# A fused cross-attention and ternary FFN block: low halves of operand sums moved up, first FFN rows one slot earlier, a ternary step moved into the FFN

### What is the reference?

```python
# x, ctx: (8, 1024, 512) f32; all weights f32
x = x + tanh(g_xattn) * attention(layernorm(x), ctx, ctx, w_q, w_k, w_v)   # causal over 1024 keys, head 512
x = x + tanh(g_ffn) * ffn(layernorm(x))
# ffn(x) = gelu(x @ T(W1).T + b1) @ T(W2).T + b2,  W1: (2048, 512), W2: (512, 2048)
# T(w): -1, 0 or 1 = clip(round(w / mean|w|), -1, 1)
```

### What does the change do?

The low half of the context sums is taken right behind the row statistics instead of behind the row normalization. The FFN's first rows start in slot 57 instead of 58, so that six of them are still done ahead of slot 63, and the third quarter's lower half moves up on GpSimd and ScalarE; for this the first tiles are read into other buffers, one slot earlier. The ternary step of slot 60 goes, so that four steps (it was three) stand in the FFN's first three units, two of them in unit 0, with three buffers for their chunks instead of one. In slot 5 the plain V product stands ahead of products 1 and 2 of the first pair.

```diff
-                  **{t: "T" for t in (29, 30, 31, 37, 38, 39, 45, 46, 53, 54, 55, 56, 60)}}
+                  **{t: "T" for t in (29, 30, 31, 37, 38, 39, 45, 46, 53, 54, 55, 56)}}
-        W_LATE = 3
+        W_LATE = 4
+        LATE_UNIT = {0: (0, 1), 1: (2,), 2: (3,)}
+
+        def w_late_at(j):
+
+            return (p32[:, :], p_s[:, 0].rearrange("p a s -> p (a s)").bitcast(F32),
+                    p_s[:, 1].rearrange("p a s -> p (a s)").bitcast(F32))[j % 3]
-        FIRST_Y = NT - 6
+        FIRST_Y = NT - 7
-            return x_ring[:, 4 + i] if g % 3 == 2 else x2_in[:, g % 3 * GT + i]
+            return x_ring[:, 4 + i] if g % 3 == 2 else x2_in[:, (i, (6, 4, 7, 5)[i])[g % 3]]
-            return X2_SPARE if e == 0 else x_ring[:, e - 1]
+            return (X2_SPARE, g32[:, 1], x_ring[:, 0], x_ring[:, 1])[e]
...
# SyncE, chunks of the late ternary steps
-            def load_late(n):
-                sp.wait_ge(w_ternary, n)
+            def load_late(j):
+                n = NW - W_LATE + j
+                if j == 0:
+                    sp.wait_ge(p_split, NT)
+                elif j < 3:
+                    sp.wait_ge(p_turned[0], p_turned_by(0, NT - 2))
+                    sp.wait_ge(p_turned[1], p_turned_by(0, NT - 1))
+                else:
+                    sp.wait_ge(w_ternary, NW - W_LATE + 1)
...
# SyncE, a slot: the first tiles one slot earlier
-                if last and t == NT - 7:
+                if last and t == NT - 8:
                     sp.wait_ge(s_mm, NT - TB)
                     for i in range(8):
                         sp.wait_ge(x2_stored[i], 2 * 16)
-                if last and NT - 7 <= t < NT - 3:
-                    load_first(t - NT + 7)
+                    load_first(0)
+                if last and t in (NT - 7, NT - 6, NT - 5):
+                    load_first(t - NT + 8)
+                if last and t == NT - 4:
+                    sp.wait_ge(sums_split, NP)
+                    load_second(0)
+                    load_second(2)
                 if last and t == NT - 3:
                     sp.wait_ge(vp_mm[3], NP)
-                    sp.wait_ge(sums_split, NP)
-                    load_group(1)
+                    load_second(1)
+                    load_second(3)
                 if last and t in (FIRST_Y + 3, FIRST_Y + 5):
                     turn_y((t - FIRST_Y - 3) // 2)
...
# SyncE behind the slots
             load_group(2)
-            sp.wait_ge(p_split, NT)
-            load_late(NW - 3)
+            for j in range(3):
+                load_late(j)
...
# GpSimd behind the slots
             last_sum(0)
+            y_lower(2)
             for U in range(NU):
...
-                if U == 0:
-                    y_lower(2)
...
# ScalarE, end of a slot
-                if last and t in (FIRST_Y + 2, FIRST_Y + 4):
+                if last and t in (FIRST_Y + 2, FIRST_Y + 4, FIRST_Y + 6):
                     y_upper((t - FIRST_Y) // 2 - 1)
# ScalarE, units
-                if U == 0:
-                    y_upper(2)
...
# VectorE, a slot
                     ln_variance(k, rk)
+                if pre is not None:
+                    ctx_parts_lower(pre)
                 if y_row is not None:
                     y_stats(y_row)
...
                 if norm:
                     ln_rows(k, rk, src, s + LN_LEAD >= 2)
-                if pre is not None:
-                    ctx_parts_lower(pre)
...
# VectorE, a ternary step
+                if n == NW - W_LATE:
+                    dve.wait_ge(x2_biased, 2)
...
# VectorE, units
-                if U < W_LATE:
-                    ternary(None, NW - W_LATE + U, p32[:, :], w_late, 16 * (U + 1))
+                for j in LATE_UNIT.get(U, ()):
+                    ternary(None, NW - W_LATE + j, w_late_at(j), w_late[j % 3], 16 * (j // 3 + 1))
...
# TensorE, a slot
+                if t == PRE_AT:
+                    v_product(it, s)
                 if pre is not None:
                     v_pre(pre)
...
-                if t + 1 < TB:
+                if t + 1 < TB and t != PRE_AT:
                     v_product(it, s)
```

More of the change, by code:

```diff
@@ L188, in gated_block @@
         w_loaded = [sem(f"w_loaded{i}") for i in range(WR)]
-        w_late = sem("w_late")
+        w_late = [sem(f"w_late{i}") for i in range(3)]
         w_summed, w_total, w_total_all, w_thresh = sem("w_summed"), sem("w_total"), sem("w_total_all"), sem("w_thresh")
@@ L369, in load_weights, with load_second @@
                 sp.dma_start(w_in[:, m % WR], src[:, k * WCH:(k + 1) * WCH]).then_inc(w_loaded[m % WR], 16)
-            def load_late(n):
-                sp.wait_ge(w_ternary, n)
+            def load_late(j):
[7 more added lines that the diff above has]
+                    sp.wait_ge(w_ternary, NW - W_LATE + 1)
                 src, _, k = W_CHUNKS[n]
-                sp.dma_start(p32[:, :], src[:, k * WCH:(k + 1) * WCH]).then_inc(w_late, 16)
+                sp.dma_start(w_late_at(j), src[:, k * WCH:(k + 1) * WCH]).then_inc(w_late[j % 3], 16)
             def load_first(e):
                 i = TILE[e]
-                if e:
-                    sp.wait_ge(x2_stored[e - 1], 16 * (NT // 8 + 1))
+                if e == 1:
+                    sp.wait_ge(w_ternary, NW - W_LATE)
+                if e >= 2:
+                    sp.wait_ge(x2_stored[e - 2], 16 * (NT // 8 + 1))
                 sp.dma_start(x2_first(e), out_tiles[i]).then_inc(x2_loaded[i], 16)
+            def load_second(i):
+                sp.dma_start(x2_at(1, i), out_tiles[GT + i]).then_inc(x2_loaded[GT + i], 16)
             def load_group(g):
@@ L500, in _ @@
                     if g == 0:
-                        load_late(NW - 2)
+                        load_late(3)
                     turn_y(2 * g + 3)
-                    if g == 0:
-                        load_late(NW - 1)
                 for i in range(GT):
@@ L586, in y_scale @@
             def y_scale(e):
-                r = e % 2
+                r = (e + 1) % 2
                 pool.wait_ge(y_var, e + 1)
@@ L1270, in y_stats @@
             def y_stats(e):
-                r, g, i = e % 2, e // GT, TILE[e % GT]
+                r, g, i = (e + 1) % 2, e // GT, TILE[e % GT]
                 dve.wait_ge(x2_loaded[g % 3 * GT + i], g // 3 * 16 + 16)
@@ L1282, in y_normal @@
             def y_normal(e):
-                r, q = e % 2, e // 2
+                r, q = (e + 1) % 2, e // 2
                 slots = (2, 4) if e % 2 == 0 else (0, 2)
```

### What does the profiler show before the change?

How to read it: one execution, slowest core, us unless ns; L and a number is a source line. 1 busy time by engine, 2 the same in 40 slices (tenths; PEclk the granted TensorE clock), 3 DMA queues, 4 the chain that set the end, 5 groups by cost and what they waited for, 6 DMA issues and landing times.

```text
span 1604.7 us, 27825 instructions
## 1 busy us (share of the span) xinstructions
PE 1559.4 (97%) x10528; PEld 1027.8 (64%) x10528; DVE 1178.0 (73%) x1996; ACT 878.5 (55%) x1589; POOL 592.5 (37%) x585
## 2 busy tenths in 40 slices
PE   8999999999999999997999999999999999999998
PEld 4556666666666666663666666666666666666665
DVE  7767778788888888886786676767676677667654
ACT  2344555544444444442666666666666666666664
POOL 4423323332423333232453453445344443345320
PEclk9999999999999999998999999999999999999999
DMA  7536767756455555545333342223223423224110
GB/s 210 138 93 156 186 138 189 148 136 152 129 145 127 148 128 137 122 107 125 97 91 65 71 99 76 76 47 99 77 76 57 89 82 85 75 56 99 50 50 27
DMA packets 310997, 170.92 MB, mean 107 GB/s; under 512 B 268544, under 2 KB 268560, under 8 KB 310608
## 3 DMA queue, kind: packets, MB, share of 16 engines
q1 hardware_dynamic: 309392, 166.52, 42.9%
q10 hardware_dynamic: 1296, 2.36, 0.4%
q0 software_dynamic: 176, 0.27, 0.1%
HBM read 70.53 MB, written 33.55 MB: 65 GB/s over the span
## 4 chain that ended last, share of the span: by engine, by line
PE 74%; DVE 15%; issue 5%; ACT 4%; DMA 1%; SPq 1%; POOL 0%; DVEq 0%; ACTq 0%
PE s_ps L1528 13%; PE e_ps L1528 13%; PE t_ps L1470 7%; PE v_ps L1470 7%; PE o_ps L1470 7%; PE s_ps L1664 7%; PE o_ps L1709 6%; PE t_ps L1623 5%; PE e_ps L1566 4%; PE m_ps L1470 3%; DVE ctx_s L945 2%; DVE negmax L1165 1%; DVE v_work L1031 1%; DVE x_ring L1229 1%; DVE xn_both L1103 1%
## 5 line engine op out<-in xcount | busy, mean ns | idle before, releaser
L1320 DVE SCALAR_TENSOR_TENSOR v_s<-xnT,sc,v_s 128x512 f16<-128x512 f32 x256 | 239.5, 956 | 105.5 <-ACT v_s L870 105.4
L863 ACT ACTIVATE xnT<-tT,b_s 128x256 f32<-128x256 f32 x384 | 174.2, 501 | 181.8 <-DVE tT L1308 63.8
L1528 PE MATMUL s_ps<-raw,v_s 128*128 128x512 f16 x1024 | 262.8, 379 | 0.8 <-DVE raw L1364 0.8
L1528 PE MATMUL e_ps<-raw,v_s 128*128 128x512 f16 x1024 | 262.8, 379 | 0.0
L1664 PE MATMUL s_ps<-ctx_s,tT 128*128 128x512 f16 (+3 forms) x1152 | 197.7, 326 | 3.3 <-DVE tT L1126 3.3
L1709 PE MATMUL o_ps<-v_s,pT 128*128 128x512 f16 x840 | 191.9, 379 | 3.9 <-DMA pT<-p_s 3.9
L870 ACT ACTIVATE v_s<-xnT,sc 128x512 f16<-128x512 f32 x256 | 176.4, 713 | 7.5
L1528 PEld LDWEIGHTS e_ps<-raw,v_s 128*128 128x128 f16 x1024 | 100.2, 98 | 120.8
L1623 PE MATMUL t_ps<-xnT,a_s 128*128 128x256 f16 x1488 | 172.7, 273 | 0.5 <-ACT a_s L838 0.5
L622 POOL TENSOR_TENSOR tT<-tT 128x512 f32<-128x512 f32 x64 | 81.8, 1278 | 235.4 <-ACT tT L890 235.4
L1664 PEld LDWEIGHTS s_ps<-ctx_s,tT 128*128 128x128 f16 x1152 | 105.7, 98 | 89.5 <-DVE tT L1126 4.8
(11 more groups left out here) (222 smaller groups left out, 2886.8 us busy)
## 6 DMA issues: line engine op xcount, KB each, us to landing
out_y<-x_ring SPq DMA_DIRECT2D x128, 256.0 KB, 2.2
x_ring<-in_x SPq DMA_DIRECT2D x63, 256.0 KB, 2.9
raw<-in_ctxT SPq DMA_DIRECT2D x28, 512.0 KB, 3.7
v_work<-out_y SPq DMA_DIRECT2D x40, 256.0 KB, 3.9
w_in<-in_w1T SPq DMA_DIRECT2D x16, 512.0 KB, 3.8
w_in<-in_w2T SPq DMA_DIRECT2D x13, 512.0 KB, 3.9
x_ring<-out_y SPq DMA_DIRECT2D x23, 256.0 KB, 3.7
xnT<-xn_both SPq DMA_TRANSPOSE x128, 2.5
```

What stands on the lines that cost most here:

```text
L863: a.activation(g32n[:, j, half * 2 * P:(half + 1) * 2 * P], src, ACT.Gelu, bias=b1_s[:, f:f + 1], scale=1.0 / YN).then_inc(g_act, 1)
L1320: v.scalar_tensor_tensor(out=g_s[:, U % 2, j, LO], in0=g32n[:, j], scalar=col(C_SG), in1=g_s[:, U % 2, j, HI], op0=ALU.mult, op1=ALU.subtr ...
L1528: last_mm = mm(y_ps[i], g_s[:, U % 2, j, a, i * P:(i + 1) * P], w2_s[:, f, :], start=(U % UG == 0 and n == 0 and a == HI), stop=(U % UG == ...
```

### How fast was the old version?

| | |
|---|---|
| median of 3 runs | 1606.66 us (1606.37 to 1607.96) |
| profiled execution | 1606.55 us, span 1604.7 us |
| TensorE busy | 1559.4 us, 97% |
| VectorE busy | 1178.0 us, 73% |
| ScalarE busy | 878.5 us, 55% |
| GpSimd busy | 592.5 us, 37% |

### Did it help?

Change in run time: -0.22%.

| | before | after |
|---|---|---|
| median, 13 runs each | 1606.66 us (1605.4 to 1609.89) | 1604.45 us (1601.79 to 1605.05) |
| span of the profiled execution | 1604.7 us | 1601.0 us |
| TensorE busy | 1559.4 us | 1561.3 us |

The kernel is 0.22% faster: the ratio is 0.9978, with a 95% interval of 0.9970 to 0.9986. That is 3.5 us by the ratio and 2.2 us by the medians, where 18 were forecast. Executions of one kernel lie up to 5.7 us apart, so small differences are read from the ratios and their intervals.

What follows compares the result with a forecast made beforehand. TensorE was taken to set the time; 10 (low halves) + 1.5 (V first) + 8 (passage) - 1.5 (stalls) = 18 us gave 1588.6 us, expected as 1589 us, 8 times in 10 between 1582 and 1598.

Steps and rivals of the forecast that it cites:

- What bounds the kernel: Whole kernel: TensorE sets the time, busy 1559.4 of 1604.7 us, hardly waiting after the first FFN unit.
- The low halves end about 2 us sooner: Attention pairs: low halves of operand sums, put right behind the row statistics, end about 2 us sooner.
- 10 of the 12.5 us of waits are won: Attention pairs: of TensorE's 12.5 us in 14 waits for low halves of operand sums, 10 us are won.
- The slower case: 28 pairs: delayed low halves of probabilities and T become later wait by 0.7 us, transition gives nothing: about 1612 us; slower 0.03.
- V first in slot 5 wins 1.5 us: Slot 5: V first fills one 2.1 us wait for the context's low half; 1.5 us counted.
- The passage wins 8 us net: Passage into the FFN: starting one slot earlier removes waits of 6.9 and 3.9 us; 8 us net won.
- 1.5 us of stalls: FFN unit 0: the two ternary steps may stall TensorE for 1 or 2 us; 1.5 subtracted in the sum.
- The new wait before the last PV: Passage into the FFN: last softmax doesn't come sooner by as much, so a new wait of 2 to 4 us.

Runs made afterwards that it cites:

- the passage alone: Kernel after with the low-half move and V first undone, leaving first FFN rows a slot earlier and slot 60's ternary step in the FFN: 1597.95 us.

### Why was the prediction wrong?

The prediction said 1589 us, 18 us faster; the kernel takes 1604.45 us, 2.2 us faster by the medians and 3.5 us by the ratio. The main cause is that moving the low half of the context sums forward, which was to win 10 us, costs 3 to 4 us when it is made alone: with that move alone the kernel took 1610.48 us against 1606.28 (ratio 1.0020, 1.0009 to 1.0030). It uncovers, and delays, a second thing that product 6 waits for, ScalarE's copy of product 1.

1. *What bounds the kernel.* Right. TensorE is the limit, and what is won or lost before the FFN stays. The two late ternary steps in unit 0 were priced at up to 2 us of stalls and cost none that shows: the one wait on a ternary step is 0.8 us in both kernels.

2. *The low halves end about 2 us sooner.* Right: within its slot the instruction ended 2.3 us earlier (440.67 against 437.23, with the slot itself 5.79 us later).

3. *So 10 of the 12.5 us of waits are won.* This step failed. The wait list names only the releaser that came last. The other one, the copy of product 1, had ended just 0.25 us before it in 13 of the 14 waits, so at most 13 x 0.25 + 0.7 = 4.0 us could be won by the low half alone (an estimate from these rows). And the move delayed that one: VectorE's normalization of the next rows started 0.5 us later, ScalarE takes the upper half of these rows first and the copy after it. The prediction counted the delay of the probabilities and of T, which indeed had slack, and left out the third instruction pushed back, the normalization. The waits went from 12.5 us on the low half to 16.2 us on the copy. The slower case that the prediction named, in which the low halves of the probabilities and of T become the later wait, is not what happened either: the waits on T went from 3.3 to 2.6 us, and there is none on the probabilities' low half. With the copy put ahead of the rows on ScalarE, everything else as in the changed kernel, the time was 1589.11 us: 15.3 us less by one exchange in ScalarE's order. And both steps are needed: the copy ahead without the move took 1597.43 us, with the move 1589.78 us, both with V in its old place in slot 5.

4. *V first in slot 5 wins 1.5 us.* Failed as well. Alone it took 1609.72 us against 1606.28 (ratio 1.0014, 1.0005 to 1.0024). It fills the wait of 2.1 us on the context, but product 6 of the next slot waits for the low half of the weight sums, which did not come sooner (product 6 at 104.21 us, before at 103.89). The work taken from ahead of that point left a hole of 3.8 us. Behind the wait of 2.1 us, too, the clock had fallen in the kernel before, but there the slower products stood ahead of product 6 and only used up time that it would have waited; behind the hole they count in full, 5.59 us for scores that took 4.70 and 1.44 us for a product that took 0.81. With the copy of product 1 ahead of the rows this cost is gone: 1589.11 us with V first and the low half moved, 1589.78 us with the low half moved and V in its old place.

5. *The passage wins 8 us net, less 1.5 us of stalls.* Close in size, 6.5 us forecast, and in part by luck: alone it took 1597.95 us, 8.3 us less than the 1606.28 of before, or 9.3 us by the ratio of 0.9942. The waits of 6.9 and 3.9 us are gone, as forecast. The wait of 6.9 us is listed under "issue", without a releaser, but it fits the turn: such a turn landed a median 6.0 us after its issue, 745.16 + 6.0 = 751.2, and the product started at 751.48. Two more waits behind them, of 0.6 and 1.0 us on the activations of unit 0, went with them and were not in the forecast, and the stalls did not come. The new wait before the last PV, put at 2 to 4 us, is 0.8 us; another of 2.4 us, not foreseen, stands before the PV of slot 61. It comes from VectorE, whose first sums of FFN weights now run beside GpSimd's lower half of the second pair of rows, one of them for 4.08 us instead of 0.68.

The sum in its measured form, by the ratios: -9.3 us for the passage, +3.2 for the move, +2.2 for slot 5, together -3.9 us, against a ratio of the whole change of 0.9978, or -3.5 us.

### What carries over to other kernels?

Before counting a wait as won, list all that the waiting instruction needs and when each of them ended; the gain is bounded by the distance to the second one (here 0.25 us of an average wait of 0.9 us, in 13 of 14 waits). Then follow every instruction that the move pushes back, through the in-order queues of the other engines, to see whether that second one is among what it feeds. And filling an early wait of the limiting engine helps only if nothing fixed in time stands behind it: if it does, the hole is only moved, and so is the stretch at a lower clock that can follow it. Ahead of the fixed point that stretch cost nothing here, behind it some 1.5 us.

### What did the runs show of the hardware that was not expected?

TensorE's clock did not answer a wait of about 2 us in the same way each time. Behind the wait of 2.11 us in slot 5 of the kernel before, the granted clock was 0.52 from 95 to 97 us and 0.63 from 97 to 99 us, and the next twelve products took 2.72 us. With the move of the low half alone the same wait, 2.10 us, left the clock at 1.00, and the same twelve products took 1.48 us. Behind the waits of 3.84 us (V first alone) and 4.29 us (the whole change) the clock was 0.50 from 104 to 106 us, and 24 score products took 5.59 and 6.76 us, where they took 4.70 us at full clock; behind 2.16 us (the whole change with the copy early) they took 6.39 us. So a stretch at the lower of the two levels (1.2 GHz instead of 2.4 GHz) cost 0.9 to 2.1 us in these scores, and not in proportion to the hole. This also moves whole executions: near the start, behind the same wait of 3.99 us, the same 24 products took 3.98 us in the trace of the kernel before and 5.20 us in that of the whole change with the copy early, which differ in nothing up to there. The Trainium skill, "TensorE: Matmul & The Clock Gate", Part 1, has it that the throttled state is the default and that activity releases it; these rows agree, as the clock fell only behind idle time.

VectorE and GpSimd held each other's instructions up. In slot 38, beside the moved low half (on VectorE from 439.40 us, for 1.27 us), GpSimd's one-column power for the row statistics, from 439.56 us, took 1.52 us; over all slots its mean went from 0.554 us in the kernel before to 0.983 us after, and it is 0.983 us with the move alone and 0.553 us with the passage alone. In the passage it is VectorE that waits (timelines of VectorE, then of GpSimd, kernel after):

```profile
733.73 1.29 DVE L1289 TENSOR_TENSOR wv_s<-w_s 128x1024 f16<-128x1024 f16 x2
734.93 4.68 DVE L1289 TENSOR_TENSOR wv_s<-wv_s,w_s 128x1024 f16<-128x1024 f16 x2
```

```profile
735.01 4.04 POOL L631 TENSOR_TENSOR v_s<-v_s 128x1792 f16<-128x1792 f32 x1 [4.14 <-ACT v_s L853]
```

The first two of the FFN weight sums take 1.29 us, the next two 4.68 us: one of these starts at 734.93 and takes 0.68 us, the other starts at 735.53, takes 4.08 us and ends just behind GpSimd's instruction of 4.04 us. The Trainium skill, "SBUF — State Buffer", section "Who interferes with whom", says that a VectorE instruction with two SBUF inputs contends with a GpSimd instruction that reads SBUF, and that the order of issue decides which one blocks. Both cases agree with that: GpSimd, started 0.16 us after VectorE, was the one held up at 439.56, and the VectorE instruction that started at 735.53, 0.52 us after GpSimd's at 735.01, was the one held up there.
